# Scaling the mix in place in PSUM and adding it to x from there; 32 row numbers read at a time

### What does this kernel compute?

```python
def L0(x, conv_w, conv_b):                 # x already group-normalized
    xf = x.reshape(b, c, hw)
    norm = sqrt(sum(xf * xf, axis=1, keepdims=True))
    xn = xf / maximum(norm, EPS)
    sim = relu(einsum('bcq,bck->bqk', xn, xn)) ** 2
    t = einsum('oc,bck->bok', conv_w, xf) + conv_b[None, :, None]
    return einsum('bqk,bck->bcq', sim, t)
x = x + L0(gn(x))
x = x + deform_conv(gn(x))                 # 3x3 deformable convolution, 9 taps, bilinear
```

### What does the change do?

`scale_mix` writes its product back into `acc` in PSUM, `add_input` reads it from there, and `scaled` is gone. So the first matmul of the next half waits for `x1_made` (the add) in place of `scaled_made` (the product). The two adds are moved nearer to the products in VectorE's order: from slot 5, place 3 to place 1, and from slot 16, place 5 to slot 15, place 6. SyncE reads 32 row numbers into registers at a time, before it issues their 32 DMAs; it read 16 before.

```diff
-ROWS_AT_ONCE, LOADED = 32, 16
+ROWS_AT_ONCE, LOADED = 32, 32
...
-        scaled = sb("scaled", [P, 2, HALF])
...
-                nc.vector.tensor_tensor(scaled[:, h, :], acc[:], inv_row[:, h, :], ALU.mult).then_inc(scaled_made, 1)
+                nc.vector.tensor_tensor(acc[:], acc[:], inv_row[:, h, :], ALU.mult).then_inc(scaled_made, 1)
...
-                nc.vector.tensor_tensor(x1[:, par, cols], x_in[:, par, cols], scaled[:, h, :],
+                nc.vector.tensor_tensor(x1[:, par, cols], x_in[:, par, cols], acc[:],
                                         ALU.add).then_inc(x1_made, 1)
...
-                    if (g, k) == (5, 3):
+                    if (g, k) == (5, 1):
                         add_input(m, 1 - par, 1)
...
-                    if (g, k) == (16, 5):
+                    if (g, k) == (15, 6):
                         add_input(n, par, 0)
...
                 if t == 0:
-                    need(pe, scaled_made, 2 * n + h)
+                    need(pe, x1_made, 2 * n + h)
                 nc.tensor.matmul(acc[:], tT[:, t, :], sim[:, u % 4, :], start=(t == 0),
                                  stop=(t == NT - 1)).then_inc(mixed, 1)
```

### What does the profiler show before the change?

The page is one execution under the profiler, slowest core; times in us unless marked ns, Lnnn a source line. Parts: engine busy times, 40 slices in busy tenths (PEclk is TensorE's granted clock), DMA queues, the critical chain, the costliest instruction groups (busy, mean ns, idle before and its releaser), DMA issues. The chain is left out here.

```text
span 2947.3 us, 65762 instructions
## 1 busy us (share of the span) xinstructions
PE 2504.8 (85%) x10306; PEld 1248.8 (42%) x10306; DVE 2248.4 (76%) x8965; ACT 1867.5 (63%) x4485; POOL 2167.2 (74%) x2279
## 2 busy tenths in 40 slices
PE   8888888888888889888888888888888888888756
PEld 4444444444444444344444444444444443444322
DVE  2687787787877878777877778778778787778776
ACT  5666666666666666666666666666666666666533
POOL 0777777777777777777777777777777777777776
PEclk9999999999999999999899999999999999999876
DMA  2777787777777777787777787877877777777776
GB/s 61 221 244 228 242 241 242 226 244 238 241 245 231 237 240 242 240 245 223 245 236 241 243 246 223 244 239 239 243 230 238 244 238 241 245 222 237 237 236 188
DMA packets 291697, 684.18 MB, mean 232 GB/s; under 512 B 46549, under 2 KB 129254, under 8 KB 291302
## 3 DMA queue, kind: packets, MB, share of 16 engines
q0 software_dynamic: 181760, 595.74, 66.8%
q1 hardware_dynamic: 109542, 85.07, 9.2%
HBM read 621.83 MB, written 58.79 MB: 231 GB/s over the span
## 5 line engine op out<-in xcount | busy, mean ns | idle before, releaser
L362 POOL DMA_INDIRECT patch<-patches,idx x2272 | 2166.5, 954 | 765.5 <-issue 551.0
L838 DVE SCALAR_TENSOR_TENSOR partial<-patch,weight,partial 128x128 f32<-128x128 f32 x4538 | 1311.1, 347 | 593.6 <-ACT partial L384 588.9
L384 ACT ACTIVATE partial<-patch,weight 128x128 f32<-128x128 f32 x2269 | 703.2, 358 | 552.4 <-DMA patch<-patches,idx 453.9
L876 PE MATMUL turned<-ident,summed 128*128 128x128 f32 x2300 | 552.6, 321 | 323.3 <-DVE summed L838 301.9
L838 DVE SCALAR_TENSOR_TENSOR summed<-patch,weight,partial 128x128 f32<-128x128 f32 x2269 | 665.5, 337 | 0.0
L884 PE MATMUL conv<-sample,wconv 128*128 128x512 f32 x1150 | 656.0, 655 | 0.0
L876 PEld LDWEIGHTS turned<-ident,summed 128*128 128x128 f32 x2300 | 311.2, 146 | 779.1 <-DVE summed L838 533.0
L913 PE MATMUL gramian<-xg 128*128 128x512 f32 x1024 | 597.3, 668 | 1.6 <-ACT relu L417 1.6
L923 PE MATMUL acc<-sim,tT 128*128 128x512 f32 x1024 | 544.8, 615 | 39.2 <-DVE scaled L614 38.5
L412 ACT ACTIVATE sample<-turned 128x512 f32<-128x512 f32 x575 | 339.0, 590 | 328.8 <-PE turned L876 326.7
L417 ACT ACTIVATE relu<-gramian 128x512 f32<-128x512 f32 x512 | 304.6, 595 | 137.6 <-PE gramian L913 137.2
(11 more groups left out here) (117 smaller groups left out, 1510.5 us busy)
## 6 DMA issues: line engine op xcount, KB each, us to landing
patch_rows<-patches SPq DMA_DIRECT2D x4096, 2.0 KB
patch<-patches,idx POOLq DMA_INDIRECT x2272, 3.6
patches<-xT SPq DMA_DIRECT2D x128, 256.0 KB
out_dram<-result SPq DMA_DIRECT2D x64, 256.0 KB, 4.1
x_in<-x_dram SPq DMA_DIRECT2D x31, 512.0 KB
patches<-xT SPq DMA_DIRECT2D x64, 128.0 KB
wconv<-w_conv_dram SPq DMA_DIRECT2D x1, 576.0 KB, 4.6
x_in<-x_dram SPq DMA_DIRECT2D x2, 256.0 KB, 2.9
```

Source lines behind the costliest of these rows:

```text
L362: nc.gpsimd.indirect_dma_start(patch[:, g % RING, j, :], None, tables[par], bass.IndirectOffsetOnAxis(ap=idx[:, par, col:col + 1], axis=0) ...
L384: last = nc.scalar.activation(partial[:, g % 2, j, :], patches_of(g, j)[:, 0:P], ACT.Copy, scale=weight[:, par, 0, col:col + 1])
L838: nc.vector.scalar_tensor_tensor(out=summed[:, g % SUMS, j, :] if c == 3 else partial[:, g % 2, j, :], in0=patches_of(g, j)[:, CORNER_AT[c ...
L876: last = nc.tensor.transpose(turned[:, j * P:(j + 1) * P], summed[:, g % SUMS, j, :], ident[:])
```

### What were the times without the change?

| what | before |
|---|---|
| median of 3 runs | 2944.73 us (2938.59 to 2950.33) |
| the profiled execution: its time, its span | 2949.2 us, 2947.3 us |
| TensorE matmuls, busy | 2504.8 us (85%) |
| VectorE, busy | 2248.4 us (76%) |
| ScalarE, busy | 1867.5 us (63%) |
| GpSimd, busy | 2167.2 us (74%) |
| software DMA queue (indirect gathers), share of 16 DMA engines | 66.8% |
| hardware DMA queue (SyncE), share of 16 DMA engines | 9.2% |

### What did the forecast say?

GpSimd's issue of 2272 gathers was taken to bound the kernel, its 2862 us unchanged and TensorE's longer hold hidden. The time before, 2944.7 us, plus 0.7 us at the start gave 2945.4; predicted 2945 us, between 2936 and 2955.

### Did it help?

About level: a run takes 0.39% less time than it did.

| | before | after |
|---|---|---|
| median of 5 runs | 2944.73 us (2938.59 to 2950.33) | 2932.43 us (2931.04 to 2933.75) |
| ratio, 95% interval | | 0.9961, 0.9950 to 0.9972 |
| profiled execution: time, span | 2949.2 us, 2947.3 us | 2931.87 us, 2930.0 us |

The traced pair is 17.3 us apart, since the traced run of before lies above its median.

The account below looks back on a forecast made before the run.

Parts of the forecast that it names:

- a loss of 0.7 us: At the start, before the first gather: the second half's first matmul waits for product and add, 0.7 us more.
- GpSimd's issue of the gathers: Whole kernel: 2272 indirect DMAs, 1.26 us apart, set the time; GpSimd hardly ever waits for a buffer or index.
- TensorE's longer hold on acc: Slot 15, second half's first matmul: waits some 1.5 us an image longer, mostly hidden, the rest within 14 us of slack.
- The rival: Table-write slots: TensorE's lag fills the nine-buffer ring; GpSimd loses 22 us in all, 2967 us; slower by over 0.5%: 0.08.
- The step that failed: GpSimd's gathers: the change removes none, so the 2862 us between first and last issue stay.
- The second step that failed: SyncE's 64 row DMAs, 29.73 us: larger reads shorten them only a little, and nobody on GpSimd's path waits for them.

### Why was the prediction wrong?

I forecast 2945 us, between 2936 and 2955, and gave 0.88 to a change within 0.5%. The kernel took 2932.43 us, 12.3 us less than before (ratio 0.9961): within 0.5%, but below the range, and a gain where I had added up a loss of 0.7 us.

**What was right.** GpSimd's issue of the gathers sets the time, before and after. TensorE's longer hold on acc was to be hidden in steady state: its waits for acc rose from 38.5 to 70.1 us, and GpSimd's span still became shorter. The rival, that this hold slows the gathers by 0.7 us an image, did not come about: GpSimd's long pauses fell from 4.8 to 1.4 us. The waits after, as who waited for whom (us, times, longest):

```profile
PE acc L922 <- DVE x L619: 70.1, 30, 4.1
```

In the start, TensorE's wait for product and add together was to cost 0.7 us. The first gather does start 0.65 us later, but that the two figures are so near is luck. Image 0's second product began 14.65 us after its first in the trace before and 15.11 after, so the wait cost 0.46 us; the other 0.19 us were there already at the first product (34.58 and 34.77 us).

**The step that failed** is "the change takes no gather away, so the 2862 us between the first issue and the last stay": 2862.6 us became 2844.8 us. It took the length of an issue, 0.946 us, for a property of the issue alone. But GpSimd's line in the trace before gave 1479 ns as the longest, and the total of 2166.5 us was 17 us above 2272 medians. The forecast's own figures did not add up either: an issue of 0.946 us and a pause of 0.30 us make 1.25 us, not the 1.26 us between issues, and 0.01 us in each of 2271 steps is some 22 us. This surplus was the place to look: 12.1 us of it stood in issues that overlapped one of the 64 adds that give x1, which read both inputs from SBUF. Of the 42 issues that began during such an add, 39 were held until it ended. The main cause of the gain is that the add now reads one input from PSUM: the holds fell from 12.1 us to nothing in the traces, of 17.8 us saved between the first issue and the last. When three more adds were put ahead of each, the kernel took 2981.53 us with both inputs in SBUF and 2959.30 us with one in PSUM, with 35.3 us of held issues and none.

The Trainium skill, "SBUF — State Buffer", section "Who interferes with whom", states that a VectorE instruction with two SBUF inputs contends with a GpSimd instruction that reads SBUF, and that one with at most one SBUF input, outside the 2-port modes, does not. The traces agree: of the 42 issues that began during a two-SBUF add (an issue's row numbers, `idx`, lie in SBUF) 39 were longer, by 0.31 us on average, and of the 34 that began during the same add from PSUM none was more than 0.02 us longer.

**The second step that failed** is that nobody on GpSimd's path was waiting for SyncE, so that its longer reads of row numbers were put at nothing. In the traced run of before GpSimd hardly waited, 4.8 us in all, but only because the held issues made it late. With the add from PSUM and reads of 16 numbers the kernel took 2943.09 us where before took 2941.65: no issue was held, and 15.8 us of waits had come up ahead of the images' first gathers, for the table that SyncE writes after its row DMAs. The reads of 32 numbers bring the table 1.7 us earlier an image, and the waits are 1.4 us in all. When the table's writes were moved ahead of the last 16 row DMAs instead, the waits were zero, and the kernel with reads of 16 took 2939.40 us where before took 2947.07. So each half of the change alone gives nothing that can be measured (the longer reads and new places with the product put back in SBUF: 2940.34 against 2941.65 us), and the two together gave 12.3 us.

**What stays open.** Issues that overlap none of these adds are also longer than the median, 5.1 us in all before and 2.9 us after; the long ones overlap VectorE's small operations on positions and weights, which I did not change, so that these hold issues too is not shown. Why a median issue lasts 946 ns in one trace and 949 in another is not settled either; two traces of one chip already differ by 1 ns. The holds of one kernel come from one trace each: with both inputs in SBUF they were 12.1 us in the kernel before, 5.1 us in the same kernel with the table written earlier and 8.0 us with the adds at their new places, so how much of the 12.3 us they make in another execution is not known. The new places of the adds were never undone alone. The changed kernel itself was timed only in the pair at the top, so its gain and those of the other kernels are compared by their ratios to before.

### What carries over to other kernels?

Where GpSimd issues DMAs back to back, compare its total busy time with the count times the median, and look at what VectorE was doing when a long issue began; here a 128x512 add whose two inputs lie in SBUF cost GpSimd up to 0.53 us even though VectorE had time to spare. Taking one input from PSUM, where it already was, removed that at no cost to VectorE. And before you say that a second chain has slack, ask how much of it is there only because the first one is late: here the held issues hid a table that came just in time, and mending either alone showed nothing.

### What did the runs show of the hardware that was not expected?

- In the kernel before, an issue was held if it began during one of the 64 adds that give x1, from both inputs in SBUF, and not in the add's last 0.12 us; it then ended 0.81 to 0.82 us after the add's end, so the loss per issue was anything up to 0.53 us. It depends on where the add falls in GpSimd's rhythm of 1.25 us.
- With three SBUF adds back to back, an issue can be held past the one in which it began: 2.41 us in place of 0.95 through all three, and 2.72 us at the longest. Of 55 held issues 29 were let go before the third add ended, and 26 only at its end.
- An add of 128x512 lasts 0.68 us on average whether its second input is in SBUF or in PSUM. All 64 of before took 671 to 692 ns, those that met an issue included. But where an add from SBUF and an issue began within 25 ns of each other, it could be the add that was longer: three took 704 to 723 ns in the kernel with the product put back in SBUF, and one took 747 ns among the added ones, while the issue took its usual 0.94 to 0.95 us.
